# Value order in the routing, a wait before the last experts' weights, and unread TensorE passes

### What is the reference?

```python
# first experts: each row goes to one of 8
scores = x @ wr + br
expert_id = argmax(scores)
h = gelu(x @ w1[e] + b1[e]);  y = h @ w2[e] + b2[e]
...
# second attention
Qn, Kn, Vn = layernorm(Q), layernorm(K), layernorm(V)
q, k, v = split_heads(Qn @ wq), split_heads(Kn @ wk), split_heads(Vn @ wv)   # 16 heads of 64
qn, kn = l2norm(q), l2norm(k)
attn = einsum('bhqd,bhkd->bhqk', qn, kn)          # no softmax
out = einsum('bhqk,bhkd->bhqd', attn, v)          # so K and V can be multiplied first
x = Q + out @ wo + bo
h = gelu(layernorm(x) @ w1 + b1)
return x + h @ w2 + b2
```

### What does the change do?

In the routing the values are made, kept and divided in the order part 2, 0, 1 (`VALUE_ORDER`), with other PSUM banks for them; GpSimd takes the roots of part 2 after scatter 1 and those of part 1 after scatter 3 (before: part 1 after scatter 2, part 2 after scatter 4); the first two groups of pair products wait for parts 2 and 0 alone. In the second attention SyncE's two weight loads wait for the second of GpSimd's loads of X. TensorE gets passes whose result nobody reads, each an identity of 128 x 128 against 512 float32 columns: 3 at the routing's end, 4 at the beginning and 10 at the end of the first experts, 5 and 2 around the second attention's first transposes, 2 and 4 in its turn 0, and 4 in its turn 1.

```diff
--- before.py
+++ after.py
@@ -1058,9 +1058,15 @@
                     if n != 0:
                         down(before(i))
 
+                for _ in range(4):
+                    nc.tensor.matmul(k.PS[:, 7, :], k.ident,
+                                     k.keyval1[:, 1, 0:2, :].rearrange("p c d -> p (c d)"), start=True, stop=True)
                 turn((0, 0))
                 tiles_of(pe, tile)
                 down(divmod(count - 1, 2))
+                for _ in range(10):
+                    nc.tensor.matmul(k.PS[:, 7, :], k.ident,
+                                     k.keyval1[:, 1, 0:2, :].rearrange("p c d -> p (c d)"), start=True, stop=True)
 
             @block.scalar
             def _(act):
@@ -1278,7 +1284,8 @@
         pairs_made, pairs_ready, keyvals_made, keyvals_kept = (sem(n) for n in (
             "pairs_made", "pairs_ready", "keyvals_made", "keyvals_kept"))
         RANKS, COUNTS = TILES * E0, 2 * TILES * E0
-        KEY_BANKS, VALUE_BANKS, PAIR_BANKS, KEYVAL_BANKS = (4, 6, 4), (6, 4, 6), (0, 1, 2, 3), (4, 6)
+        KEY_BANKS, VALUE_BANKS, PAIR_BANKS, KEYVAL_BANKS = (4, 6, 4), (4, 6, 6), (0, 1, 2, 3), (4, 6)
+        VALUE_ORDER = (2, 0, 1)
         PAIRS_AT_ONCE = 4
         GROUPS1 = BATCH * IC // PAIRS_AT_ONCE
         experts_known = sem("experts_known")
@@ -1307,16 +1314,16 @@
                     project(n, k.wk1, KEY_BANKS[n]).then_inc(keys_made, 1)
 
                 def values(n):
-                    pe.wait_ge(keys_kept, min(n + 2, 3))
-                    if n == 2:
+                    pe.wait_ge(keys_kept, 2 if n == 2 else 3)
+                    if n == 1:
                         pe.wait_ge(values_kept, 1)
                     project(n, k.wv1, VALUE_BANKS[n]).then_inc(values_made, 1)
 
                 def pair_products(g):
                     b = g * PAIRS_AT_ONCE // IC
                     tail = slice(32 * b, 32 * b + TAIL)
+                    pe.wait_ge(values_ready, 2 + b)
                     if g == 0:
-                        pe.wait_ge(values_ready, 3)
                         pe.wait_ge(keys_kept, 3)
                     for m in range(PAIRS_AT_ONCE):
                         i = (g * PAIRS_AT_ONCE + m) % IC
@@ -1349,13 +1356,16 @@
                 nc.tensor.matmul(k.PS[:, BANK_RANK, COUNTS:COUNTS + E0], k.small["ones"], upto[:, TILES, :],
                                  start=True, stop=True).then_inc(ranked, 1)
                 keys(2)
-                for n in range(3):
+                for n in VALUE_ORDER:
                     values(n)
                 pair_products(0)
                 for g in range(GROUPS1):
                     if g + 1 < GROUPS1:
                         pair_products(g + 1)
                     keyval_products(g)
+                for _ in range(3):
+                    nc.tensor.matmul(k.PS[:, PAIR_BANKS[0], :], k.ident,
+                                     k.wo1[:, 0:2, :].rearrange("p c d -> p (c d)"), start=True, stop=True)
 
             @block.scalar
             def _(act):
@@ -1368,7 +1378,7 @@
 
                 def keep_values(n):
                     rows = KEY_PARTS[n][1]
-                    act.wait_ge(values_made, n + 1)
+                    act.wait_ge(values_made, VALUE_ORDER.index(n) + 1)
                     nc.scalar.activation(
                         vn[0:rows, n, :],
                         k.PS[0:rows, VALUE_BANKS[n]:VALUE_BANKS[n] + 2, :].rearrange("p b f -> p (b f)"),
@@ -1399,7 +1409,7 @@
 
                 def root_keys(n):
                     rows = KEY_PARTS[n][1]
-                    pool.wait_ge(keys_summed, n + 1)
+                    pool.wait_ge(keys_summed, 3 if n else 1)
                     nc.gpsimd.tensor_tensor(norms[0:rows, n, :], norms[0:rows, n, :],
                                             k.half_pos[0:rows, 0:H1], ALU.pow).then_inc(keys_rooted, 1)
 
@@ -1411,10 +1421,10 @@
                     nc.gpsimd.indirect_dma_start(
                         out=k.slots0, out_offset=bass.IndirectOffsetOnAxis(ap=k.slot0[:, t:t + 1], axis=0),
                         in_=k.rows_out[:, t, 0:D + 1], in_offset=None).then_inc(scattered, 16)
-                    if t == 2:
+                    if t == 1:
+                        root_keys(2)
+                    if t == 3:
                         root_keys(1)
-                    if t == 4:
-                        root_keys(2)
                 pool.wait_ge(scattered, 16 * TILES)
 
             @block.vector
@@ -1431,11 +1441,11 @@
                 def scale_values(n):
                     rows = KEY_PARTS[n][1]
                     part = norms[0:rows, n, :]
-                    dve.wait_ge(keys_rooted, n + 1)
+                    dve.wait_ge(keys_rooted, (1, 3, 2)[n])
                     own.then(nc.vector.tensor_scalar(part, part, 1e-12, None, ALU.max))
                     own.then(nc.vector.reciprocal(part, part))
                     view = vn[0:rows, n, :].rearrange("p (h d) -> p h d", h=H1)
-                    dve.wait_ge(values_kept, n + 1)
+                    dve.wait_ge(values_kept, VALUE_ORDER.index(n) + 1)
                     nc.vector.tensor_tensor(view, view, wide(part, (rows, H1, HD1), 2),
                                             ALU.mult).then_inc(values_ready, 1)
 
@@ -1610,6 +1620,7 @@
         with nc.Block() as block:
             @block.sync
             def _(sp):
+                sp.wait_ge(made_in[1], 16)
                 sp.dma_start(k.w2_first[:, :, :], k.ap["e1w2"][0, :, :, :]).then_inc(k.weights_in["e1"][1], 16)
                 sp.dma_start(k.w1_first[:, :, :], k.ap["e1w1"][0, :, :, :]).then_inc(k.weights_in["e1"][0], 16)
                 for t in range(8):
@@ -1723,6 +1734,12 @@
                     nc.tensor.matmul(group_ranks(n), tri[:, :], both[:, first:first + m, :], start=True, stop=False)
                     nc.tensor.matmul(group_ranks(n), ones[:, :], earlier[:, first:first + m, :],
                                      start=False, stop=True).then_inc(ranked, 1)
+
+                def keep_busy(passes):
+
+                    for _ in range(passes):
+                        nc.tensor.matmul(k.PS[:, BANK_H, :], k.ident,
+                                         k.keyval1[:, 1, 0:2, :].rearrange("p c d -> p (c d)"), start=True, stop=True)
 
                 def turn(s):
                     if s == TPB + 1:
@@ -1738,8 +1755,12 @@
                         turn_x1(s - 2)
                     if has(s - 1):
                         attend(s - 1)
+                    if s == 0:
+                        keep_busy(2)
                     if has(s + 1):
                         turn_xh(s + 1)
+                    if s < 2:
+                        keep_busy(4)
                     if s in GROUP_CHOSEN:
                         rank_group(GROUP_CHOSEN[s], s - 2)
                     if has(s - 2):
@@ -1748,7 +1769,9 @@
                         up(s - 2)
                     turn_q(s)
 
+                keep_busy(5)
                 turn_xh(0)
+                keep_busy(2)
                 for s in range(TILES):
                     turn(s)
                 a, b, c, d = range(TILES - 4, TILES)
```

### What does the profiler show before the change?

How to read it: one execution, slowest core, us unless ns; L and a number is a source line. 1 busy time by engine, 2 the same in 40 slices (tenths; PEclk the granted TensorE clock), 3 DMA queues, 4 the chain that set the end, 5 groups by cost and what they waited for, 6 DMA issues and landing times. The chain is left out here.

```text
span 949.3 us, 16493 instructions
## 1 busy us (share of the span) xinstructions
PE 802.9 (85%) x5838; PEld 702.4 (74%) x5838; DVE 586.6 (62%) x1417; ACT 468.1 (49%) x900; POOL 343.8 (36%) x353
## 2 busy tenths in 40 slices
PE   6798787689897999999815999999999616999995
PEld 3565565467376999999704899989899616999995
DVE  5874455433503555665524778889988468677772
ACT  0134343444205677776601555554555406788881
POOL 4793322300720111122254345375462430233334
PEclk9899899989958999999957899999999757999998
DMA  7597464500315988888471000000000134677763
GB/s 250 71 235 128 99 139 102 123 1 2 132 45 215 366 316 318 309 300 312 167 159 19 1 1 2 1 33 20 27 29 12 41 126 143 201 233 234 235 178 39
DMA packets 59776, 127.29 MB, mean 134 GB/s; under 512 B 13308, under 2 KB 46240, under 8 KB 49983
## 3 DMA queue, kind: packets, MB, share of 16 engines
q1 hardware_dynamic: 39214, 104.93, 32.5%
q0 software_dynamic: 20208, 20.21, 12.6%
q10 hardware_dynamic: 288, 1.31, 0.3%
HBM read 102.46 MB, written 25.80 MB: 135 GB/s over the span
## 5 line engine op out<-in xcount | busy, mean ns | idle before, releaser
L160 PE MATMUL PS<-w_high,e_hT_high 128*128 128x256 f32 x376 | 108.7, 289 | 1.0 <-issue 1.0
L160 PE MATMUL PS<-w_low,e_hT_high 128*128 128x256 f32 x376 | 105.9, 282 | 0.0
L160 PE MATMUL PS<-w_high,e_hT_low 128*128 128x256 f32 x376 | 105.8, 281 | 0.0
L2411 POOL DMA_INDIRECT out<-keyval,e_to x24 | 49.6, 2066 | 119.4 <-DVE keyval L2464 112.7
L1911 POOL TENSOR_TENSOR rn<-ss,half_neg 128x16 f32<-128x16 f32 x16 | 46.7, 2916 | 92.7 <-DVE ss L2023 92.7
L1113 POOL TENSOR_TENSOR e_seen<-half_neg 128x1 f32 (+1 forms) x23 | 13.9, 603 | 163.9 <-DVE e_y L1157 163.9
L160 PEld LDWEIGHTS PS<-w_high,e_hT_high 128*128 128x128 f32 x376 | 71.4, 190 | 1.3 <-issue 1.3
L160 PEld LDWEIGHTS PS<-w_low,e_hT_high 128*128 128x128 f32 x376 | 71.5, 190 | 0.0
L160 PEld LDWEIGHTS PS<-w_high,e_hT_low 128*128 128x128 f32 x376 | 71.4, 190 | 0.0
L566 PE MATMUL PS<-keys,q_high 128*128 128x308 f32 x128 | 50.5, 414 | 19.4 <-DVE peak L824 17.3
L2421 DVE TENSOR_TENSOR w_low<-w_sb,w_high 128x2048 fp32r<-128x2048 f32 x22 | 50.3, 2288 | 26.8 <-ACT w_high L2369 26.8
(11 more groups left out here) (319 smaller groups left out, 2401.8 us busy)
## 6 DMA issues: line engine op xcount, KB each, us to landing
w_sb<-in_e0w SPq DMA_DIRECT2D x24, 1024.0 KB, 7.2
w_sb<-in_e1w SPq DMA_DIRECT2D x23, 1024.0 KB, 5.3
e_w_other<-in_e0w SPq DMA_DIRECT2D x22, 1024.0 KB, 7.1
stack<-q_dram POOLq DMA_DIRECT2D x48, 128.0 KB, 5.3
slots<-zeros SPq DMA_DIRECT2D x6, 520.0 KB, 6.2
e_rows<-slots SPq DMA_DIRECT2D x12, 260.0 KB, 6.5
e_rows<-slots SPq DMA_DIRECT2D x23, 128.5 KB, 3.2
slots<-zeros SPq DMA_DIRECT2D x5, 514.0 KB, 6.6
```

The source lines that it names most:

```text
L160: ins = nc.tensor.matmul(out, left(a), right(b), start=first and n == 0, stop=last and n == 2)
L2411: nc.gpsimd.indirect_dma_start(out=k.out, out_offset=bass.IndirectOffsetOnAxis(ap=to[:, i, n:n + 1], axis=0), in_=y[:, i % Y_RING, n, :], ...
```

### How fast was the old version?

| what | value |
|---|---|
| median time | 952.22 us |
| the profiled execution's time | 951.08 us |
| its span | 949.3 us |
| TensorE (PE) busy | 802.9 us, 85% |
| VectorE (DVE) / ScalarE (ACT) / GpSimd (POOL) busy | 586.6 / 468.1 / 343.8 us |
| granted TensorE clock, whole span | 0.92 |

### What was predicted before the run?

TensorE was taken to bound the kernel, waiting at the two changed places and then working at half clock. Routing 13, first experts 1 and second attention 7 summed to 21 us, 931 us; predicted 932, 8 in 10 between 925 and 941.

### Did it help?

The kernel now needs 1.2% less time.

| | before | after |
|---|---|---|
| median time (range), three executions each | 952.22 us (950.69 to 956.07) | 941.60 us (940.85 to 942.93) |
| the profiled execution's time | 951.08 us | 941.6 us |
| its span | 949.3 us | 939.7 us |
| TensorE busy | 802.9 us | 827.8 us |
| granted TensorE clock, whole span | 0.92 | 0.943 |

The ratio of the times is 0.9882, 95% interval 0.9833 to 0.9932: faster, by about 10.6 us. The forecast was 932 us with a range of 925 to 941; the gain came at half its forecast size, and the median lies 0.6 us above the range.

The account below looks back on a forecast made before the run.

Parts of the forecast that it names:

- the lost wait: Routing, before the pair products: TensorE's 4.40 us idle goes, as parts 2 and 0 are divided before the values end.
- nothing stops TensorE: Routing after the values end at 253.7 us: four pair and four output groups take 20.4 us at full clock, ending 274.1.
- The gain of the stage: Routing: with three unread passes at 0.89 us each, work ends at 276.8 instead of 290.1 us; gain 13 us.
- the strongest way to end slower: Routing pair products lose the clock; half-clock passes push the ten and the turns by 6 us each: near 957; slower 0.02.
- First experts: gain 1.45 us, forecast 1: First experts' opening: four unread passes (3.6 us) fill the wait for rows and keep the clock; 1 us gained.
- the next weights hold the rest back: First experts: the next weights hold back most of what the kept clock gives, leaving 1 us.
- The ten at the end: End of the first experts: ten unread passes take 8.9 us, end at 479.8 before next work at 482; free.
- Second attention's opening: gain 4.7 us, forecast 7: Second attention: earlier rows and a better clock gain 7 us, lasting to the end since TensorE is full from 540.
- the earlier arrival of the rows: Second attention: rows reach VectorE 8.8 us after issue beside 2 MB of weights; alone, an estimated 4 us less.
- the clock (5 returned, less 2 that the passes take): Second attention up to 530 us: clock held up returns some 5 us; passes in turns 0 and 1 take 2.
- the sum's tacit one: Second attention: the sum 13 + 1 + 7 counts the rows' 4 us earlier arrival in full within the 7.

### Why was the prediction half right?

**What made the kernel faster.** The main cause is the value order. Before, TensorE stood idle for 4.40 us in front of the pair products, until the last part of the values was divided, and then worked at clock 0.50 from 258.14 to about 282 us. In the new order the 58 rows of part 2 are divided while the other values are still being made, and the first two groups of pair products no longer wait for the values of the second batch (divided from 255.01 us), so the products start at 253.69 us, at full clock. With this order alone the kernel took 941.7 us against 950.7, ratio 0.9907 (0.9879 to 0.9935), and the whole change gave 0.9882 (0.9833 to 0.9932). The forecast of the direction, of the lost wait and of its cause was right.

**The step that failed: full clock without a wait.** The time of the routing's last part was mis-sized. The forecast said that once the wait is gone "nothing stops TensorE", so that four pair groups at 3.2 us and four output groups at 1.9 us take 20.4 us. They took 26.7 us (253.69 to 280.39). TensorE was busy without a pause, and its clock still went from 1.00 to 0.50 at 258.57 us, 4.9 us after the first pair product, and averaged 0.71 to 0.79 from 254 to 278. The gain of the stage was 7.0 us and not 13; this is over half of what the whole gain was short of the forecast. In another execution with the same products (the new order and the wait of the weight loads, no unread passes) the clock fell at 257.79 us but was back by 264.75, and the same work took 23.5 us: the loss was 3.1 us there. The forecast named the right thing as the strongest way to end slower ("the sparse pair products lose the clock anyway"), but left it out of its sum. A row of the kernel before had shown it: the granted clock was 0.50 from 270 to 280 with TensorE busy for all of 10.00 us, and such work had run since 258.14. TensorE's being busy did not raise the clock there, and in the changed kernel it did not hold it.

**Why these products are sparse.** Each pair product over 128 partitions is followed by one over 26, and each then needs 0.41 us at full clock, its weights beginning to load only as it begins. With the products over 26 partitions replaced by more products over 128, each took 0.22 us, the weights being loaded under the product before; the clock stayed at 1.00 and the kernel took 929.3 us, where order and wait alone took 939.0 in the same job. With them replaced by unread products of 256 columns the stage is dense and its four pair groups are only 2.7 us shorter at full clock; the clock stayed at 1.00 too and the kernel took 927.4 us. Beside the kernel before, the ratios of the two are 0.9805 (0.9760 to 0.9851) and 0.9776 (0.9732 to 0.9821), and that of the changed kernel in its own job is 0.9882 (0.9833 to 0.9932); only the second is clear of it. Both leave the 26 rows out of the result, so they price the cause and are not versions to keep. Both also take away spacing and 26-partition products together, so which of the two costs the clock stays open. The Trainium skill, TensorE: Matmul & The Clock Gate, section "Back-to-back issue gap", says that the spacing of matmuls is set by weight load and matmul together; the trace agrees, 0.41 us where the load is in the open and 0.22 where it is hidden. In the section "The mechanism" of the same page of the Trainium skill the engine pulls a weight load ahead when it goes to the background weights or to rows without conflict. The products over 128 rows use the same rows one behind the other, so by that rule it is the background weights that let their loads go ahead, and the trace has them begin 0.11 us ahead. Why the loads are not pulled ahead where 128 and 26 rows alternate, no run here shows.

**The fall without a gap.** Before the change the clock was 0.50 behind an idle time, from 253.74 to 258.14 us; in the changed kernel it fell at 258.57 us without one. By the section "HAM oscillation — how this bites in real kernels" of the Trainium skill's TensorE: Matmul & The Clock Gate it is gaps in TensorE's work that cost the clock. The first case fits that. The second does not; there the measurement decides: what TensorE does while busy matters as well as its gaps.

**First experts: gain 1.45 us, forecast 1.** Right in kind: behind four unread passes the first group of products takes 3.81 us, against 5.41 with the new order and no passes, and only part of that reaches the stage's end. That the next weights hold the rest back was not looked at. The ten at the end ran from 462.20 to 471.05 us, before the next stage's first work at 473.8, and cost nothing:

```profile
462.20 8.85 PE L1068 MATMUL PS<-keyval,plain_pack 128*128 128x512 f32 x20
...
473.79 1.19 PE L1741 MATMUL PS<-keyval,plain_pack 128*128 128x512 f32 x1 [2.74 <-PEq L977]
```

**Second attention's opening: gain 4.7 us, forecast 7.** The forecast gave 4 us to the earlier arrival of the rows and 3 to the clock (5 returned, less 2 that the passes take). They came 5.5 us earlier after their issue, but GpSimd was still issuing its other loads (7.03 us for six), and could take the first roots only at 481.65 us; so only 2.35 us of it reached the normalised rows. The step that failed is the sum's tacit one, that VectorE's wait for the rows was the only one there. With the wait of the weight loads alone the stretch was 2.9 us shorter than before, with the unread passes alone 1.6 us; together that is 4.5 of the 4.7.

**The passes as a whole.** Alone they gave 0.998 (0.9952 to 1.0009), and without them order and wait gave 0.9894 (0.9858 to 0.9930), beside 0.9882 for the whole change. By the traces they return 0.9 us in the first experts, whose stage took 189.83 us and 190.74 with the order alone, and 1.6 us in the second attention's opening, and spend some at the routing's end, where three passes of 0.89 us stand in front of the stage's end: the first row load came 1.6 us later than with the order alone. These differences are of the size by which single executions differ, so what the passes bring on balance is not shown. A mean granted clock of 0.94 instead of 0.92 was not time won.

**The last 3.6 us.** From turn 15 of the second attention to the end, the same instructions took 234.2 us before and 237.8 after. It isn't shown to belong to the change: the same stretch took 234.2, 236.0, 237.5, 235.1, 235.2 and 235.4 us in the six other traces, with the passes in the third to fifth of them and not in the others; the two longest had the passes, but so had two of the shorter ones. It goes with the clock, which falls in this execution in stretches where it did not before. The executions of one kernel differ the same way: the kernel before ran in 946.98 us at a mean clock of 0.929 and in 956.36 us at 0.917. What decides where it falls in one execution was not found.

### What carries over to other kernels?

In this kernel a wait in front of TensorE cost its length and then the clock behind it, so reorder the work that ends the wait first (here a part of 58 rows made last and needed first). A busy TensorE is not a dense one: look at the spacing of its products and at whether the weight loads run ahead of them, and mistrust a forecast of full clock for small products over changing numbers of partitions. Unread passes raise the mean clock of the records; judge them by the time, and put none in front of a stage's end. A gain in one trace of a stage is to be held against a second execution, as the clock can fall at another place in it.

### What did the runs show of the hardware that was not expected?

- The granted clock fell from 1.00 to 0.50 with no idle time before it, 4.5 to 4.9 us after TensorE went over to products of 128 and 26 partitions in turn, 0.41 us apart (at 258.57 us in the changed kernel, 258.51 with the order alone, 257.79 with order and wait). In the last of these it then held at 1.00 through 16 more such products. With products over 128 partitions alone, 0.22 us apart, or with 256-column products in place of those over 26 partitions, it stayed at 1.00.
- Products of 128 columns take 0.22 us each behind products over the same 128 partitions, and 0.41 us each where 128 and 26 partitions alternate. Whether grouping them by partitions, with all rows kept, gives the 0.22 us was not measured.
- The first load of 128 KB onto X lands 3.3 us after its issue where no weights are being loaded, and 8.8 us beside two weight loads of 1 MB; but GpSimd is taken for 7.03 us by issuing six loads onto X (128 to 512 KB), which then sets the pace.
